# The attention's first rows turned, projected and normed inside the mixer's last two turns, and the mixer's last layernorm run in the attention

## The diff under test

- The mixer's TensorE program turns the attention's rows of step 0 in turn 7 (`turn_next`, 8 transposes), projects them in turn 8 behind the up products `m` = 0 to 3 (`project_next`, 24 products) and turns the normed rows of chunk 0 at the end of turn 9 (`turn_normed`, 8 transposes). The copies, the squares, the norms and the scaled rows that belong to them go into the mixer's VectorE, ScalarE and GpSimd programs; GpSimd's lie between its hidden-layer splits of turn 8.
- The weights of the attention and the scale chain of the nodes, which were handled in turn 8 (VectorE) are now handled in turn 7; the store of step 6 is applied at `m` = 5 instead of 3 in turn 8.
- Turn 9 no longer runs the mixer's last layernorm; it only adds the residual. The statistics, the square root and the store of step 7 run in the attention's `body(0)`, in the first three pairs (`previous_rows`) and at the fourth (`normalise_previous`).
- `body(-1)` of the attention is gone. Its memsets move from VectorE to GpSimd.
- SBUF tensors of the mixer are placed by hand, so that what both phases use keeps its place. The renamed `ahead` -> `more` is left out below, as are placement lines.

```diff
@@ -260,9 +293,11 @@
         LAST = STEPS - 1
 
         wq, wo, om = next_weights(early)
-        NEXT = STEPS
+        NEXT = STEPS - 1
+        FT_BANK, FQ_BANK, FN_BANK = (1, 3), (0, 2, 1, 3), (0, 2)
         WQ, WO = KD * 3 * D, KD * D
         omr = w2raw[:, 0:PAIRS * P]
+        HIGH, LOW, KBIAS, QBIAS, AMP, LNA, NONE = (slice(n, n + 1) for n in range(7))
 
         def is_(i, n):
...
+                    sp.dma_start(ahead.bq[:], bqkv.partition_broadcast(P)).then_inc(s["bq_in"], 16)
+                    sp.wait_ge(s["stored"], PRIMED + 16)
+                    sp.dma_start(x0[:], x2[0]).then_inc(x0_in, 16)
+                if ends_ffn(i) and not is_(i, STEPS + 1):
                     sp.wait_ge(s["out_ready"], PRIMED + i - 1)
                     sp.dma_start(x2[i - 2], out[:]).then_inc(s["stored"], 16)
                 if is_(i, NEXT):
                     sp.wait_ge(s["next_lo"], 1)
                     sp.dma_start(omr, flat(omega)).then_inc(s["omega_in"], 16)
-                    sp.wait_ge(s["stored"], PRIMED + 16)
-                    sp.dma_start(x0[:], x2[0]).then_inc(x0_in, 16)
 
             turns(sp, body)
...
 
             def clear(n):
                 gp.dma_start(cleared[n], zeros[:]).then_inc(zeros_done, 16)
+
+            def next_squares(half):
+                gp.wait_ge(s["fq_out"], 2 * half + 2)
+                bb = slice(2 * half, 2 * half + 2)
+                gp.tensor_tensor(ahead.sq[:, bb], ahead.qk[:, bb], ahead.qk[:, bb], ALU.mult).then_inc(s["next_sq"], 1)
+
+            def next_normed():
+                gp.wait_ge(s["next_root"], 1)
+                for c in range(KD):
+                    heads_of = lambda ap: ap.rearrange("p b (s c h d) -> p (b s) c h d", s=2, c=KD, d=HD)[:, :, c]
+                    gp.tensor_tensor(heads_of(ahead.sq[:]), heads_of(ahead.qk[:]),
+                                     ahead.nrm[:, 1, :].rearrange("p (m c h) -> p m c h", c=KD, h=HEADS1 // KD)[:, :, c].unsqueeze(3).to_broadcast(
+                                         [P, 2 * BATCH, HEADS1 // KD, HD]), ALU.mult).then_inc(s["next_qn"], 1)
 
             def body(i, k):
                 if not isinstance(i, int) or 1 <= i < STEPS:
...
+                    if is_(i, STEPS) and m in (4, 5):
+                        next_squares(m - 4)
+                    if is_(i, STEPS) and m == MT - 1:
+                        next_normed()
                     if m == 4 and has_ssd(i):
...
+                    if is_(i, STEPS - 1) and m in (3, 4):
+                        turn_next(m - 3)
+                    if is_(i, STEPS) and m < 4:
+                        project_next(m)
                     if m in (5, 6) and has_ssd(i):
                         turn(i, m - 5)
                     if m >= 2 and has_ffn(i):
                         down(i - 1, m - 2)
                     elif m < 2 and ends_ffn(i):
                         down(i - 2, MT + m - 2)
+                if is_(i, STEPS + 1):
+                    for c in range(2):
+                        turn_normed(c)
+
+            def turn_next(kd):
+                if kd == 0:
+                    pe.wait_ge(x0_in, 16)
+                    pe.wait_ge(s["y_read"], STEPS)
+                for b in range(BATCH):
+                    mm = pe.transpose(ps[:, FT_BANK[kd], b * P:(b + 1) * P], x0[:, b, kd * P:(kd + 1) * P], ids[:])
+                mm.then_inc(s["ft_done"], 1)
+
+            def project_next(b):
+                if b == 0:
+                    pe.wait_ge(s["ft_lo"], KD)
+                    pe.wait_ge(s["next_lo"], 1)
+                for q in range(3 * KD):
+                    kd, (xp, wp) = q // 3, PARTS[q % 3]
+                    mm = pe.matmul(ps[:, FQ_BANK[b], :], ahead.xts[:, xp, kd, b * P:(b + 1) * P], wq[:, wp, kd, 0:2 * D],
+                                   start=q == 0, stop=q == 3 * KD - 1)
+                mm.then_inc(s["fq_done"], 1)
+
+            def turn_normed(c):
+                if c == 0:
+                    pe.wait_ge(s["next_qn"], 1)
+                    pe.wait_ge(s["fq_out"], 2)
+                for b in range(BATCH):
+                    mm = pe.transpose(ps[:, FN_BANK[c], b * P:(b + 1) * P], ahead.sq[:, b, 2 * c * P:(2 * c + 1) * P], ids[:])
+                mm.then_inc(s["fn_done"], 1)
...
             def apply_fed(i):
-                if ends_ffn(i):
+                if ends_ffn(i) and not is_(i, STEPS + 1):
                     act.wait_ge(s["scales_ready"], i + 1)
...
+                    if is_(i, STEPS - 1) and m in (4, 5):
+                        next_high(m - 4)
+                    if is_(i, STEPS) and m == MT - 1:
                         act.wait_ge(s["omega_scaled"], 1)
                         act.activation(flat(om[:, 0]), omr, ACT.Copy).then_inc(s["omega_hi"], 1)
                     if m == 3:
                         apply_mixed(i)
+                    if m == (5 if is_(i, STEPS) else 3):
                         apply_fed(i)
-                    if m == 4 and ahead:
+                    if m == 4 and more:
                         decays(i + 1)
                     if m in (5, 6) and has_ssd(i):
                         turned_high(i, k, m - 5)
+                if is_(i, STEPS + 1):
+                    act.wait_ge(s["amp_ready"], 1)
+                    act.activation(fc[:, LNA], fc[:, QBIAS], ACT.Ln).then_inc(s["ln_done"], 1)
+                    for c in range(2):
+                        act.wait_ge(s["fn_done"], c + 1)
+                        act.activation(ahead.qkt[:, 0, 2 * c, :], ps[:, FN_BANK[c], :], ACT.Copy).then_inc(s["fn_hi"], 1)
+
+            def next_high(kd):
+                act.wait_ge(s["ft_done"], kd + 1)
+                act.activation(ahead.xts[:, 0, kd, :], ps[:, FT_BANK[kd], :], ACT.Copy).then_inc(s["ft_hi"], 1)
 
...
@@ -854,7 +953,6 @@
                 ve.tensor_tensor(flat(wo[:, 1]), w2raw[:, WQ:WQ + WO], flat(wo[:, 0]).bitcast(F32), ALU.subtract).then_inc(s["next_lo"], 1)
 
             def node_scales():
-                HIGH, LOW, KBIAS, QBIAS, AMP, LNA, NONE = (slice(n, n + 1) for n in range(7))
                 ve.wait_ge(s["nodes_in"], 48)
                 pre.mark(ve.tensor_scalar(fc[:, HIGH], nw[:, 0:1], 20.0, None, ALU.add))
                 pre.mark(ve.tensor_scalar(fc[:, LOW], nw[:, 0:1], -20.0, None, ALU.add))
@@ -863,6 +961,7 @@
                 pre.mark(ve.tensor_scalar(fc[:, QBIAS], fc[:, AMP], TINY, None, ALU.max))
                 pre.mark(ve.tensor_scalar(fc[:, NONE], fc[:, AMP], TINY, -1e30, ALU.is_lt, ALU.mult))
                 pre.link(ve.tensor_scalar(ns[:, 1], ns[:, 0], 0.0, 2.0, ALU.max, ALU.mult))
+                ve.sem_inc(s["amp_ready"], 1)
                 rsqrt(pre, ns[:, 1], ns[:, 2], ns[:, 3], nsi[:])
                 pre.link(ve.tensor_tensor(ns[:, 1], ns[:, 1], ns[:, 2], ALU.mult))
...
+            nv, nr, nt = (ahead.nrm[:, n, :] for n in range(3))
+
+            def next_low_rows(kd):
+                ve.wait_ge(s["ft_hi"], kd + 1)
+                ve.tensor_tensor(ahead.xts[:, 1, kd, :], ps[:, FT_BANK[kd], :], ahead.xts[:, 0, kd, :].bitcast(F32), ALU.subtract).then_inc(s["ft_lo"], 1)
+
+            def next_projected(b):
+                ve.wait_ge(s["fq_done"], b + 1)
+                if b == 0:
+                    ve.wait_ge(s["bq_in"], 16)
+                ve.tensor_tensor(ahead.qk[:, b, :], ps[:, FQ_BANK[b], :], ahead.bq[:, 0:2 * D], ALU.add).then_inc(s["fq_out"], 1)
+
+            def next_norms():
+                per = BATCH * HEADS1
+                for half in range(2):
+                    ve.wait_ge(s["next_sq"], half + 1)
+                    pre.mark(ve.tensor_reduce(nv[:, half * per:(half + 1) * per],
+                                              ahead.sq[:, 2 * half:2 * half + 2].rearrange("p b (n d) -> p (b n) d", d=HD), AX.X, ALU.add))
+                pre.wait()
+                pre.link(ve.tensor_scalar(nv, nv, 1e-24, None, ALU.max))
+                rsqrt(pre, nv, nr, nt, ahead.nrmi[:], s["next_root"])
+
+            def next_normed_low(c):
+                ve.wait_ge(s["fn_hi"], c + 1)
+                ve.tensor_tensor(ahead.qkt[:, 1, 2 * c, :], ps[:, FN_BANK[c], :], ahead.qkt[:, 0, 2 * c, :].bitcast(F32), ALU.subtract)
+
             def body(i, k):
-                ahead = has_ssd(i) and (not isinstance(i, int) or i + 1 < STEPS)
-                if is_(i, NEXT + 1):
+                more = has_ssd(i) and (not isinstance(i, int) or i + 1 < STEPS)
+                if is_(i, STEPS + 1):
                     omega_low()
+                    ve.wait_ge(s["ln_done"], 1)
+                    pre.link(ve.tensor_tensor(fc[:, QBIAS], fc[:, LNA], fc[:, KBIAS], ALU.add))
+                    ve.tensor_tensor(fc[:, QBIAS], fc[:, QBIAS], fc[:, NONE], ALU.add)
+                    fed(STEPS - 1, k)
+                    for c in range(2):
+                        next_normed_low(c)
+                    return
                 if has_ssd(i):
                     mixed(i, k)
                     ve.wait_ge(s["y_read"], i + 1)
```

(124 more changed lines are left out.)

82 lines of the change are left out of this document (28 added, 54 removed).

## The program it belongs to

```python
x = _layernorm(x + _L0_attn_ref(x, ...))          # mixer, 4 x 1024 x 256
x = _layernorm(x + _L0_ffn_ref(x, ...))           # gelu(x @ w1 + b1) @ w2 + b2, 256 -> 1024 -> 256
x = _layernorm(x + _L1_attn_ref(x, ...))
x = _layernorm(x + _L1_ffn_ref(x, ...))           # experts

# _L1_attn_ref, cut: 16 heads of 16
qkv = x @ Wqkv + bqkv
q, k, v = split(qkv)
xn = x / max(norm(x), 1e-12)                      # of each head of q and of k
proj = einsum('bhtd,rhdm->rbhtm', xn, omega)
feat = exp(clip(proj * sqrt_2s - s, -20, 20)) / sqrt(32) * sqrt(weights)
# causal linear attention over the features, in chunks of 128 rows
out = ctx / max(den, 1e-6)
return out @ Wout + bout
```

## Where the time went without the edit

| what | value |
|---|---|
| median of 3 runs (lowest, highest) | 1517.87 us (1514.83, 1519.9) |
| the profiled execution | 1513.16 us, span 1511.6 us, mean granted clock 0.958 |
| TensorE matmul busy | 1373.0 us (91%) |
| VectorE / ScalarE / GpSimd busy | 910.2 us (60%) / 687.0 us (45%) / 538.0 us (36%) |

### Profiler output for the unedited kernel

The page is one execution under the profiler, slowest core; times in us unless marked ns, Lnnn a source line. Parts: engine busy times, 40 slices in busy tenths (PEclk is TensorE's granted clock), DMA queues, the critical chain, the costliest instruction groups (busy, mean ns, idle before and its releaser), DMA issues. The chain is left out here.

```text
span 1511.6 us, 34084 instructions
## 1 busy us (share of the span) xinstructions
PE 1373.0 (91%) x12248; PEld 1190.9 (79%) x12248; DVE 910.2 (60%) x1931; ACT 687.0 (45%) x1260; POOL 538.0 (36%) x487
## 2 busy tenths in 40 slices
PE   6889999947999999999997999999979999999980
PEld 5778888835677777767776888888869999999980
DVE  4757666565777877877865174444445555555545
ACT  2447766623445455445444233222225555555543
POOL 0235554421244454454310006423104444444440
PEclk9799999977999999999998999999989999999995
DMA  6333422051033134132017104332268888888866
GB/s 230 120 128 106 153 96 103 17 176 48 2 113 123 64 123 133 63 123 92 29 58 269 40 28 155 100 144 76 72 152 237 234 241 235 233 236 237 238 144 227
DMA packets 101065, 204.00 MB, mean 135 GB/s; under 512 B 18432, under 2 KB 72576, under 8 KB 94720
## 3 DMA queue, kind: packets, MB, share of 16 engines
q1 hardware_dynamic: 75888, 144.66, 29.9%
q0 software_dynamic: 23088, 54.31, 12.7%
q10 hardware_dynamic: 2016, 4.08, 0.7%
HBM read 144.46 MB, written 58.55 MB: 134 GB/s over the span
## 5 line engine op out<-in xcount | busy, mean ns | idle before, releaser
L2248 PE MATMUL ps<-e_xhl,e_whl 128*128 128x256 f32 x1872 | 249.2, 283 | 4.2 <-DMA e_whl<-wlo 4.2
L2248 PEld LDWEIGHTS ps<-e_xhl,e_whl 128*128 128x128 f32 x1872 | 233.9, 190 | 4.8 <-issue 4.8
L1822 PE MATMUL ps<-s_xhl,s_whl 128*128 128x512 f32 x768 | 192.6, 400 | 6.1 <-PEq L938 6.1
L1822 PEld LDWEIGHTS ps<-s_xhl,s_whl 128*128 128x128 f32 x768 | 143.6, 192 | 35.3 <-issue 6.3
L2144 POOL DMA_INDIRECT xs<-e_y,e_slot_id x78 | 121.9, 1563 | 85.3 <-ACT e_y L2175 70.7
L414 POOL TENSOR_TENSOR b_hhl<-b_h,b_hhl 128x512 fp32r<-128x512 f32 x64 | 94.9, 1485 | 138.0 <-ACT b_hhl L641 112.1
L2228 PE MATMUL ps<-e_whl,e_ghl 128*128 128x256 f32 x936 | 137.8, 283 | 0.5 <-DVE e_ghl L2322 0.5
L2310 DVE TENSOR_TENSOR e_g<-ps,e_act_h 128x256 f32<-128x256 f32 x156 | 66.3, 425 | 114.0 <-ACT e_act_h L2189 114.0
L2228 PEld LDWEIGHTS ps<-e_whl,e_ghl 128*128 128x128 f32 x936 | 120.5, 188 | 0.7 <-ACT e_ghl L2199 0.7
L2002 DVE TENSOR_TENSOR d_g<-ps,d_act_h 128x512 f32<-128x512 f32 x64 | 44.3, 692 | 123.2 <-PE ps L1822 87.7
L507 PE MATMUL ps<-b_w,b_hhl 128*128 128x256 f32 x768 | 105.5, 287 | 6.4 <-DVE b_turned_rows L734 5.4
(11 more groups left out here) (328 smaller groups left out, 2656.3 us busy)
## 6 DMA issues: line engine op xcount, KB each, us to landing
e_whl<-wlo SPq DMA_DIRECT2D x39, 1024.0 KB, 5.1
e_whl<-wlo SPq DMA_DIRECT2D x39, 512.0 KB, 3.7
c_eraw<-in_expert_w POOLq DMA_DIRECT2D x24, 512.0 KB, 4.8
wlo<-c_elo POOLq DMA_DIRECT2D x24, 512.0 KB, 3.0
wall<-in_expert_w SPq DMA_DIRECT2D x8, 1536.0 KB, 8.0
xg<-b_zeros POOLq DMA_DIRECT2D x13, 780.0 KB, 3.9
e_xr<-xg SPq DMA_DIRECT2D x39, 260.0 KB, 3.9
x<-rows_out SPq DMA_DIRECT2D x16, 512.0 KB, 3.3
```

The source lines that it names most:

```text
L1822: mm = pe.matmul(ps[:, H + 2 * (m % 2) + w, :], whl[:, wp, e, lo:lo + P], xhl[:, k, xp, kd, :], start=q == 0, stop=q == 3 * KD - 1)
L2248: mm = pe.matmul(ps[:, H + m, w * SLOT:(w + 1) * SLOT], whl[:, k, wp, lo:lo + P], xhl[:, k, xp, kd, :], start=q == 0, stop=q == 3 * KD - 1)
```

## A guess before measuring

TensorE was taken to bound the kernel on both sides of the border, but not at it, where latencies chain; 25.3 + 7.4 + 1 - 6.2 - 1 - 1.5 - 2.5 = 22.5 us, from 1517.9 to about 1495.5 us, range 1489 to 1504 us.

## Measured

Change in run time: -1.7%.

| kernel | median (lowest to highest) | profiled execution | its span |
|---|---|---|---|
| before | 1518.3 us (1514.83 to 1519.9, 4 runs) | 1513.16 us | 1511.6 us |
| after | 1490.05 us (1489.61 to 1492.38, 4 runs) | 1489.9 us | 1488.3 us |

The ratio is 0.983 with a 95% interval of 0.9813 to 0.9846: the kernel is 1.7% faster (the two medians of the table alone give 0.981), near the lower end of the forecast range of 1489 to 1504 us. Against the 19 executions of the kernel before that the experiments brought (median 1516.46 us, 1510.13 to 1520.1), the saving is 26.4 us.

The account below looks back on a forecast made before the run.

Parts of the forecast that it names:

- the attention's first body: Between the attention's start (324.87 us) and its first features (350.12 us): the change takes this out, saving 25.3 us.
- the mixer's end: From last down product to attention's start, 13.4 us: without the last layernorm about 6 us stay, saving 7.4 us.
- projections: The 24 projections now in TensorE's full stream, at the up products' rate in turn 8: 6.2 us given back.
- first transposes: The first transposes of the attention's rows, now in TensorE's full stream: about 1 us given back.
- GpSimd's squares: On GpSimd, in order ahead of hidden-layer splits: 1.5 us given back.
- The mixer's tail: What stays at the mixer's end: residual add, transposes of normed rows, their copies and barrier, estimated at 6 us in all.
- the way to the other side: Rival: queues hide nothing, turn 8 stops, norm chain stands in full; 39.6 us replace 38.7, about 1519 us; within 0.3%: 0.05.
- The projections and transposes in TensorE's stream: Work inserted in the mixer's TensorE stream: 6.2 us projections, about 1 us first transposes, 1.5 us for GpSimd's squares.
- The layernorm among the first clips: Layernorm (4.9 us) on VectorE between the attention's first clips, where TensorE is busy 28.91 of 30 us: costs 2.5 us.
- The 1 us from a higher clock behind a shorter gap: Behind the border gap, where the granted clock averaged 0.83: a shorter gap brings about 1 us back.

## Looking back

### Why the prediction was right, and which of its terms were off

The main cause is the one forecast, with its size: the change took a chain of latencies off the border between two phases. Before, TensorE's last product of the mixer and the attention's first features were 38.66 us apart (38.73 us in a second trace), a stretch in which TensorE was busy for 10.95 us: two times 8 transposes of 1.94 us and the 24 projections in 7.07 us. After, they are 9.25 us apart, and turn 8 of the mixer is 4.9 us longer. That is 29.4 - 4.9 = 24.5 us saved up to the first features, where the prediction had 25.3 (the attention's first body) + 7.4 (the mixer's end) - 6.2 (projections) - 1 (first transposes) - 1.5 (GpSimd's squares) = 24.0 us. The kernel went from 1518.3 to 1490.05 us where 1495.5 us was forecast. The mechanism was right; the sizes of four of its terms were not, one of them for a wait that it left out, and their errors partly cancel.

Both halves of the change lie in series on that chain, each shown by itself. With only the last layernorm moved into the attention the distance was 32.13 us and the kernel took 1509.22 us, 7.2 us less than the median of 19 executions of the kernel before. With all of the change but the layernorm, which stayed in the mixer, the distance was 17.83 us and the kernel took 1501.34 us, 11.3 us more than with the whole change (9.7 us between the two profiled executions). The two don't quite add up: moving the layernorm shortens the distance by 6.5 us alone and by 8.6 us beside the other half. In both cases it takes 7.3 us off the way to the barrier. Alone, 0.8 us of it is lost on the 24 projections behind the barrier, which took 7.86 us in place of 7.07 us at a lower granted clock (0.71, before 0.80). Beside the other half 1.3 us more is won, because the statistics of the unused half (1.39 us), which were made in VectorE's idle time before, would stand in the chain once its queue is filled with the attention's work. The node scales handled a turn earlier and the placement by hand belong to the half with the projections; no run takes them alone.

**The 25.3 us of the attention's first body.** Right: it is gone, and the first features follow the barrier at once.

**The mixer's tail, forecast at 6 us.** This is what stays between the last down product and the features: the residual add, the transposes of the normed rows, their copies and the barrier. It is 9.25 us. Without TensorE's wait for the scaled rows the rest is 5.6 us, near the 6 us of the parts that the forecast counted. That is partly luck: two additions of 128x1 elements held VectorE until 320.26 us, beside GpSimd's scaling, and pushed its residual add and low parts back; by my estimate this costs about 1 us (the copies were done at 321.01 us, so low parts of 0.69 us could have ended at 321.7 us in place of 322.65 us). What the forecast left out is that the norm chain, though most of it is covered by turn 8, isn't all covered. The roots are ready at 315.4 us, after the last down product's end at 314.73 us, and GpSimd's first scaled half ends at 318.40 us; TensorE waits 3.67 us for it. With one in place of three Newton steps in that chain, 1.98 us less work on VectorE, the distance fell by 1.99 us, to 7.26 us. The prediction had this only as the way to the other side, where the whole chain of 13.2 us from the last projection to the features stood behind the last down product; the wait that it added to the counted parts was 3.7 us.

**The projections and transposes in TensorE's stream, forecast at 8.7 us with the stalls.** They cost 4.9 us. The up products follow each other at 4.22 us with a projection between them and at 2.82 us without: 1.40 us each, 5.6 us for four, of which 0.7 us is won back from waits for GpSimd's low parts that stood in turn 8 before (the up products at 293.69 and 305.35 us came 0.31 and 0.38 us late). The first transposes cost nothing that can be seen: from the 20th up product to turn 8 both kernels take 140 us (140.08 and 140.00). They do push the up products of turn 7 apart by 0.43 us twice (3.25 us in place of 2.82 us), but waits for ScalarE of 0.32 and 0.46 us, which TensorE had in that turn before, are gone. GpSimd's squares of 1.9 us, for which 1.5 us of stall was forecast, cost none: at `m` = 6 and 7 the up products keep their 2.82 us. Work put into a stream that has waits of its own costs less than its rate.

**The layernorm among the first clips, forecast at 2.5 us.** Moved out of the mixer, its small operations lie on VectorE between the clips of the first pairs of heads. It costs at most 0.4 us, and not clearly anything. From the first features to the fifth the kernels without it among the pairs take 24.98 and 25.02 us (the kernel before, twice) and 25.13 us (the whole change but the layernorm); those with it take 25.40 us (only the layernorm moved), 25.26 us (the whole change) and 24.63 us (the whole change with one Newton step in the norms). The clip behind the layernorm's roots does start later, 3.05 us after its features where it was 1.03 us, but scores are made one pair behind the features, so TensorE has other products to make. The forecast took a stretch that is 28.91 of 30 us busy on TensorE to have no room on VectorE; VectorE was busy 18.10 of those 30 us.

**The 1 us from a higher clock behind a shorter gap.** It didn't come in the kernel after. The granted clock over the first 30 us from the features on is 0.82, before it was 0.83, and the first six feature products take 1.65 us in both, where a later six take 0.97 us. Here is the window of the kernel after, at the border and behind it (us, busy us of PE, PEld, DVE, ACT, POOL, then the granted clock, the DMA share and GB/s):

```profile
313.00:324.00 11.00, 3.72 (x23) 3.11 (x22) 9.35 (x15) 2.24 (x4) 4.74 (x2) 0.71 0.00 0
324.00:354.00 30.00, 29.10 (x267) 22.30 (x268) 21.31 (x43) 14.72 (x25) 5.99 (x7) 0.82 0.58 215
354.00:394.00 40.00, 37.03 (x560) 27.80 (x558) 30.51 (x52) 17.79 (x33) 11.60 (x7) 1.00 0.07 24
```

The first row takes in the last 1.7 us of the down products. In the gap itself, 314.73 to 323.98 us, TensorE was busy for 1.97 us and the granted clock averaged 0.65; at the transposes it was 0.50, the lower of its two levels (1.2 of 2.4 GHz), and behind the gap it was low again for a time, which 0.82 as a mean over 30 us shows. Even the gap of 7.26 us in the kernel with one Newton step was followed by first feature products of 1.64 us and 30 us at 0.84. The Trainium skill, TensorE: Matmul & The Clock Gate, section "What's actually happening", says the same of the direction: the array runs at half rate when it has been idle and at full rate once it has been busy. The trace agrees, with a mean of 0.65 in the gap and 1.00 from 354 us on.

**What the terms make together.** 22.5 us forecast, plus 3.8 (projections) - 3.25 (tail) + 2.2 (layernorm) - 1 (clock) = 24.3 us. So 6.0 us of terms priced too high stand against 4.25 us priced too low, and that the forecast sum came within 2 us of the terms as measured is in part luck. The traces differ by 23.3 us of span, of which 1.6 us was gained before turn 8, where other traces with the same mixer start scatter by as much (284.51 and 285.21 us to turn 8, against 283.31 us), and 1.5 us was lost in the shared experts. The medians differ by 28.3 us, and by 26.4 us against the 19 later executions of the kernel before; the interval of the ratio stands for 23 to 28 us. The difference between 24 and 28 us isn't explained by anything in the traces: the kernel before scatters from 1510.1 to 1520.1 us, both of its profiled executions took 1513.2 us, and the kernel after scatters less (1489.61 to 1492.38 us, over only 4 runs). That part of the point forecast's miss stays open.

### What to carry to other kernels

At a barrier between phases measure the distance from the last product of one to the first of the next, and list what stands in it: here 38.7 us held 10.95 us of work of the engine that bounds the kernel, and moving the chain's parts to either side of the barrier saved 24.5 us. A chain moved ahead must end ahead of the stream that covers it; look for its last link, since what it ends late comes back in full (1.98 us of work off it gave 1.99 us). Price inserted work by the waits that it displaces as well as by its rate, and price small work on a second engine by that engine's idle time and by the lag of the pipeline, not by how busy the bounding engine is.

### What the runs showed of the hardware

Two additions of 128x1 elements on VectorE (L1008, L1009) took 1.77 and 1.86 us beside GpSimd's scaling of the rows, where the same additions took 0.13 and 0.16 us in the attention of the kernel before, with GpSimd idle; in the experiments with the layernorm put back and with one Newton step they took 1.77 and 1.85 to 1.86 us again. The first ends with the first of GpSimd's two instructions (318.4 us), and the second with the other (320.2 us). GpSimd's two instructions took 4.74 us together beside VectorE's subtraction of 128x1024 (315.34 to 316.56 us), and 3.82 us alone. This is one engine held for the whole instruction of the other. The Trainium skill, SBUF — State Buffer, section "Who interferes with whom", has that rule: a VectorE instruction with two SBUF inputs and a GpSimd instruction that reads SBUF share a read interface, and the second to issue blocks until the first has finished. The traces agree, with the durations above; and the cost was that the residual add and the low parts came behind the additions at 320.18 us, about 1 us later than they could have by the estimate above. No run moved the additions.

The same 8 transposes at the mixer's end took 1.97, 1.32 and 1.09 us in three traces (the whole change, with the layernorm put back, with one Newton step) at mean granted clocks of 0.50, 0.76 and 1.00, behind waits of 3.67, 3.66 and 1.70 us. The first two waits are equal and the clocks aren't, so the length of the wait alone doesn't set it.

From the first to the last up product of the shared experts, the same instructions took 300.32, 300.32, 301.80, 301.81, 301.80 and 303.43 us in six traces (in the order before twice, one Newton step, after, layernorm back in the mixer, only the layernorm moved). The first 35 us of that stretch show mean granted clocks of 0.83 (before), 0.84 (after) and 0.78 (only the layernorm moved), and the next 32 to 35 us 0.95, 0.90 and 0.90. A difference of 1 to 3 us far behind a change can come from when the clock steps alone.
